# Two buffers in turn for the sums and for the result rows in the last part of a graph kernel

## The diff under test

The buffer SG becomes a pair that the groups use in turn, with a semaphore for each. The result rows are written to A for even groups and to B for odd ones, again with a semaphore for the stores of each. The loops of SyncE, GpSimd, ScalarE and VectorE over the groups are written out, so that buffers are chosen when the program is built; TensorE's loop stays. Waits are added that keep rstd and the statistics (GpSimd waits for ScalarE's scaling of the group before) and the shift's inputs (VectorE waits for the shift of the group before) whole.

```diff
-        SG = in_space(0, TABLES, SPAN)
+        SG = [in_space(b * TABLES * SPAN, TABLES, SPAN) for b in range(2)]
...
-        sums_in = sem("sums_in")
+        sums_in = [sem(f"sums_in{b}") for b in range(2)]
         sums_used = sem("sums_used")
-        out_stored = sem("out_stored")
+        out_stored = [sem(f"out_stored{b}") for b in range(2)]
...
             def load_sums(g):
-                sp.wait_ge(sums_used, g)
+                if g >= 2:
+                    sp.wait_ge(sums_used, g - 1)
                 for t in range(TABLES):
                     rows = sums_d[t][0:NODES, :].rearrange("(b p) d -> p b d", p=P)
-                    sp.dma_start(SG[:, t, :].rearrange("p (a b) -> p a b", b=P),
-                                 rows[:, ds(g * GROUP, GROUP), :]).then_inc(sums_in, 16)
-
-            load_sums(0)
-            with sp.Fori(1, GROUPS) as g:
+                    sp.dma_start(SG[g % 2][:, t, :].rearrange("p (a b) -> p a b", b=P),
+                                 rows[:, g * GROUP:(g + 1) * GROUP, :]).then_inc(sums_in[g % 2], 16)
+
+            for g in range(GROUPS):
                 load_sums(g)
-            sp.wait_ge(out_stored, 16 * GROUPS)
+            for b in range(2):
+                sp.wait_ge(out_stored[b], 16 * len(range(b, GROUPS, 2)))
...
-            with pool.Fori(0, GROUPS) as g:
+            for g in range(GROUPS):
+                if g >= 1:
+                    pool.wait_ge(t_ready[4], g)
                 rsqrt(5, g, 0)
                 shifts(5, g, g, 0)
...
             def finish(g):
-                normalise(A, A, 5, g, 0).then_inc(t_ready[4], 1)
+                rows = (A, B)[g % 2]
+                normalise(rows, rows, 5, g, 0).then_inc(t_ready[4], 1)
                 act.wait_ge(t_ready[4], g + 1)
-                act.dma_start(out.rearrange("(b p) d -> p b d", p=P)[:, ds(g * GROUP, GROUP), :], A[:]
-                              ).then_inc(out_stored, 16)
+                act.dma_start(out.rearrange("(b p) d -> p b d", p=P)[:, g * GROUP:(g + 1) * GROUP, :], rows[:]
+                              ).then_inc(out_stored[g % 2], 16)
 
             evacuate_last(0)
-            with act.Fori(0, GROUPS - 1) as g:
+            for g in range(GROUPS - 1):
                 evacuate_last(g + 1)
                 finish(g)
             finish(GROUPS - 1)
...
             def mean_rows(g):
 
-                dve.wait_ge(sums_in, g * (16 * TABLES) + 16 * TABLES)
-                nc.vector.tensor_reduce(S1, SG.rearrange("p t n -> p n t"), axis=AX.X, op=ALU.add
+                dve.wait_ge(sums_in[g % 2], (g // 2 + 1) * (16 * TABLES))
+                nc.vector.tensor_reduce(S1, SG[g % 2].rearrange("p t n -> p n t"), axis=AX.X, op=ALU.add
                                         ).then_inc(sums_used, 1)
...
             def result(g):
                 dve.wait_ge(product[4], g + 1)
-                dve.wait_ge(out_stored, g * 16)
-                nc.vector.tensor_tensor(A[:], D, x_group(g), ALU.add).then_inc(product_read[4], 1)
+                if g >= 2:
+                    dve.wait_ge(out_stored[g % 2], g // 2 * 16)
+                rows = (A, B)[g % 2]
+                nc.vector.tensor_tensor(rows[:], D, x_group(g), ALU.add).then_inc(product_read[4], 1)
                 dve.wait_ge(product_read[4], g + 1)
-                statistics(5, A[:], 0, True)
+                if g >= 1:
+                    dve.wait_ge(shift_ready[5], g)
+                statistics(5, rows[:], 0, True)
 
             mean_rows(0)
-            with dve.Fori(0, GROUPS - 1) as g:
-                step.enter(g, 2)
+            for g in range(GROUPS - 1):
                 mean_rows(g + 1)
                 result(g)
-                step.leave(GROUPS - 1)
             result(GROUPS - 1)
```

## The program it belongs to

```python
def _L3_gnn_ref(x, W, edge_src, edge_dst, edge_val):
    msgs = edge_val[:, None] * x[edge_dst]
    h1 = jax.ops.segment_sum(msgs, edge_src, num_segments=n)
    degree = jax.ops.segment_sum(edge_val, edge_src, num_segments=n)
    h1 = h1 / (degree[:, None] + 1e-06)
    return jnp.concatenate([x, h1], axis=1) @ W
...
x = _layernorm(x + _L3_gnn_ref(x, L3_gnn_W, src, dst, edge_weight), axis=-1)
```

## Baseline

| | |
|---|---|
| median of 3 runs | 6497.35 us (6470.69 to 6503.04) |
| profiled execution: its time | 6483.55 us |
| profiled execution: its span | 6481.4 us |
| mean granted TensorE clock | 0.649 |
| busy: GpSimd / TensorE / VectorE / ScalarE | 4522.0 / 4044.2 / 2965.2 / 1006.2 us |
| first load of sums issued | 6361.50 us |
| first result's addition starts (L1140) | 6384.52 us |
| last result's addition starts | 6470.00 us |

### Its profile

How to read it: one execution, slowest core, us unless ns; L and a number is a source line. 1 busy time by engine, 2 the same in 40 slices (tenths; PEclk the granted TensorE clock), 3 DMA queues, 4 the chain that set the end, 5 groups by cost and what they waited for, 6 DMA issues and landing times.

```text
span 6481.4 us, 88485 instructions
## 1 busy us (share of the span) xinstructions
PE 4044.2 (62%) x21054; PEld 3386.2 (52%) x21106; DVE 2965.2 (46%) x6658; ACT 1006.2 (16%) x3007; POOL 4522.0 (70%) x4226
## 2 busy tenths in 40 slices
PE   3343435566666555555556888888876666666663
PEld 3333334456666543333335888888644445444553
DVE  5555554455555555555564555555651111111113
ACT  2222222000000000000002111111232222222222
POOL 7777774477777757777764777777238888888882
PEclk6565565565555666555657999999975555555556
DMA  3111111211111111111113555554125555555543
GB/s 92 52 52 52 52 52 37 100 51 51 51 51 52 51 55 52 52 52 52 53 44 108 153 149 154 149 152 149 46 43 72 71 72 71 72 71 71 72 68 89
DMA packets 553405, 484.66 MB, mean 75 GB/s; under 512 B 100697, under 2 KB 479961, under 8 KB 553378
## 3 DMA queue, kind: packets, MB, share of 16 engines
q0 software_dynamic: 226304, 272.90, 20.9%
q1 hardware_dynamic: 316370, 198.41, 10.5%
q10 hardware_dynamic: 10704, 13.04, 0.5%
HBM read 399.56 MB, written 84.39 MB: 75 GB/s over the span
## 4 chain that ended last, share of the span: by engine, by line
DMA 26%; PE 19%; POOL 19%; issue 16%; DVE 2%; ACT 1%; ACTq 0%; POOLq 0%; DVEq 0%; SPq 0%
DMA sums<-R,RX 16%; POOL space L450 14%; DMA space<-table,IX 7%; PE ps L1211 7%; POOL sums L514 4%; PE ps L1285 2%; PE ps L1286 2%; DMA space<-table_p,IX 2%; PE ps L1295 2%; PE ps L1304 2%; PE ps L1284 2%; PE ps L1272 1%; POOL rstd L465 1%; DMA out_x<-A 1%; PE ps L1223 0%
## 5 line engine op out<-in xcount | busy, mean ns | idle before, releaser
L450 POOL DMA_INDIRECT space<-table,IX x1664 | 1580.5, 950 | 616.1 <-issue 531.3
L1211 PE MATMUL ps<-space 128*128 128x128 f32 x4992 | 1162.8, 427 | 1220.5 <-DMA space<-table,IX 618.5
L1211 PEld LDWEIGHTS ps<-space 128*128 128x128 f32 x4992 | 1078.5, 328 | 1298.0 <-ACT space L561 614.7
L514 POOL DMA_INDIRECT sums<-R,RX x832 | 1286.8, 1547 | 274.7 <-issue 202.3
L862 DVE TENSOR_TENSOR acc<-acc,ps 128x128 f32 x2496 | 715.2, 287 | 1011.1 <-PE ps L1211 759.7
L450 POOL DMA_INDIRECT space<-table_p,IX x832 | 786.1, 945 | 318.3 <-issue 265.7
L450 POOL DMA_INDIRECT space<-in_x,IX x832 | 789.3, 949 | 270.9 <-issue 265.6
L1384 PE MATMUL ps<-Mw,ET 128*128 128x128 f32 x1664 | 428.3, 438 | 489.3 <-ACT Mw L718 489.3
L1114 DVE TENSOR_TENSOR ET<-ps,srcF 128x512 f32<-128x512 f32 x208 | 143.8, 691 | 1176.8 <-PE ps L1384 1176.8
L1384 PEld LDWEIGHTS ps<-Mw,ET 128*128 128x128 f32 x1664 | 368.0, 325 | 549.3 <-ACT Mw L718 410.4
L538 ACT COPY IX<-srcI 128x8 int32 (+1 forms) x424 | 82.3, 195 | 2880.9 <-DMA space<-table,IX 2076.7
(11 more groups left out here) (170 smaller groups left out, 5831.2 us busy)
## 6 DMA issues: line engine op xcount, KB each, us to landing
space<-in_edge_attr_t SPq DMA_DIRECT2D x104, 512.0 KB
space<-table_q SPq DMA_DIRECT2D x832, 64.0 KB
space<-table_x SPq DMA_DIRECT2D x832, 64.0 KB
space<-table,IX POOLq DMA_INDIRECT x1664, 2.5
space<-in_x,IX POOLq DMA_INDIRECT x832, 2.5
space<-table_p,IX POOLq DMA_INDIRECT x832
sums<-R,RX POOLq DMA_INDIRECT x832, 3.3
sums<-zeros ACTq DMA_DIRECT2D x30, 320.0 KB, 3.7
```

The source lines that it names most:

```text
L450: pool.indirect_dma_start(G[b][:, j, :], None, table, bass.IndirectOffsetOnAxis(ap=IX[b][:, j:j + 1].bitcast(u32), axis=0),).then_inc(gath ...
L514: pool.indirect_dma_start(sums_d[table], bass.IndirectOffsetOnAxis(ap=RX[q % 2][:, j:j + 1].bitcast(u32), axis=0), R[q % 2][:, j, :], None ...
L1211: last = mm(bank(2 * b, 2)[:, j * P:(j + 1) * P], rows[:, j, :], O[b][:, j, :], start=True, stop=True)
```

## A guess before measuring

The prediction took TensorE's transposes, products and ScalarE's copies to bound each period once the store left: six periods of 10.5 us instead of 85.5 us save 22.5 us, net about -21 us of 6497, giving 6475 us, between 6453 and 6494 us.

## Timing with the edit

Run time went down by 0.66%.

| | before | after |
|---|---|---|
| median | 6494.92 us (5 runs, 6470.69 to 6503.04) | 6447.13 us (5 runs, 6438.87 to 6455.20) |
| ratio after to before | | 0.9934, 95% interval 0.9911 to 0.9956 |
| profiled execution: its span | 6481.4 us | 6445.3 us |
| first load of sums issued | 6361.50 us | 6360.31 us |
| first addition starts | 6384.52 us | 6384.08 us |

The kernel is 0.7% faster. The medians differ by 47.8 us, and the interval holds 29 to 58 us. In the two traces 34.9 us of it lie in the last part: the six periods between the seven additions took 85.5 us and take 49.7 us, and the two ends of the part hardly moved (23.0 to 23.8 us ahead of the first addition, 11.4 to 11.5 us behind the last).

The account below looks back on a forecast made before the run.

Parts of the forecast that it names:

- The store ends each period: In the part after the final scatter, each addition waits for the result store: 7.1 us beside loads, 2.8 us without.
- The second sums buffer gives little alone: Loads of sums two groups ahead in the last part: little gain alone, since after group 1 loads no longer ended waits.
- a ring around TensorE: TensorE's transposes and products plus ScalarE's copies bind next between additions: 10.5 us a group, 8 us at fast clock.
- VectorE at 9.1 us: VectorE's need per group in the last part: 8.3 us busy, about 9.1 us with handoffs, just under TensorE's limit.
- TensorE's share of the ring: Per group in the last part: 8.5 us of transposes and products, mostly at slow clock; some 5 us at fast clock.
- DMA needs 9.8 us a group: Loads and stores in the last part: 1.83 MB a group over 16 engines at 188 GB/s, close behind VectorE.
- The ends of the part: Around the seven additions: first result stays near 6384 us, and 11.4 us behind the last addition stays.
- The loops written out cost and gain the same: Seven groups written out in the last part: less loop handling against more instruction fetching, 1 us each, cancelling.
- the forecast's way to a slower kernel: In the last part, load and store contention plus written-out code stalls eat the gain, giving 6505 us; slower: chance 0.03.
- The sum of 21 us off: Whole kernel: net about -21 us of 6497, or 0.3%, mainly from six shorter periods between additions saving 22.5 us.

## Looking back

### Why the prediction was wrong

The main cause of the gain is that the wait for the store of the result rows left the chain, with the load of the sums kept out of it at the same time: the six periods between the additions fell from 85.5 to 49.7 us, and from the first load to the end the last part fell from 119.9 to 85.0 us. The kernel went from 6494.92 to 6447.13 us, ratio 0.9934 (0.9911 to 0.9956).

- **The store ends each period, 7.1 us beside loads and 2.8 us without them.** Right, and shown: with only the sums in two buffers the store stayed the last wait in every period, in three of them at 6.6 to 6.9 us and then at 2.75 us, and 79.6 us passed between the first and the last addition.
- **The second sums buffer gives little alone.** Right as it stands: the loops alone written out gave 82.3 us between the additions, with the sums buffer added 79.6 us, in one trace each. But the prediction did not say what it is worth beside the row buffers. With the rows alone in two buffers the load became the last wait and the additions spanned 61.6 us; with both pairs 49.7 us. So it is worth 2.7 us alone and 11.9 us with the other.
- **What binds next is a ring around TensorE (transposes, ScalarE's two copies, products), 10.5 us a group at a mixed clock, in all six periods.** This step failed. Five periods took 8.55 us and the last, which has no reduction beside it, 7.00 us. VectorE sets the five: it is busy for 8.13 us and loses 0.4 us between its instructions. Without its copy of 0.63 us four of the five went to 8.01 us, while TensorE's work stayed the same. The prediction had put VectorE at 9.1 us, second to TensorE; it was first, at 8.55 us. The ring was the shorter one: at the fast clock it took 7.00 us, as the last period shows. The prediction had put 8 us for that, with about 1 us of handoffs, which came to some 0.1 us.
- **TensorE's share of the ring stays as the old periods show it, with the granted clock at 0.71 to 0.86.** This is the term that was mis-sized most. It was read from periods in which TensorE waited for the store. TensorE was busy for 7.7 to 8.6 us in each of the first five of them; after the change it was 4.82 us in the first and 5.14 us in the others, with the clock at 1.00 in all six periods. When the changed kernel ran again, one period had a clock of 0.80, inside the range that the prediction took, and still took 8.55 us. So what binds next would not have been the ring even then.

  A mean clock also counts the time in which TensorE does nothing (the stretch behind the last addition has a clock of 0.70 and no TensorE work), so its busy time is the better measure. From the first transpose to the last product, a group took 7.0 us with 5.14 us of TensorE's work, 8.3 us with 6.50 us (that one period), 10.2 us with 8.42 us (a period with only the rows in two buffers), and 11.4 us in the first group after the change, wholly at 1.2 GHz. Had TensorE's work stayed at 7.7 to 8.6 us, the ring would by these figures have been about 9.6 to 10.5 us and the six periods 8 to 13 us longer. That is an estimate, beside the 13.3 us by which six periods of 10.5 us overshoot the 49.7 us.

  No run held the clock down alone, so the link from shorter waits to the faster clock is read from traces, not isolated. It is not strict either: before, TensorE waited 4.9 to 5.9 us for the addition in four periods, with clocks of 0.71 to 0.74; in the repeat the clock fell to 0.80 after waits of no more than 2.0 us, as long as those in periods that stayed at 1.00. The Trainium skill, TensorE: Matmul & The Clock Gate, section What's actually happening, says that a gate passes half or all of the clock by how busy TensorE has recently been. The granted clocks of the kernels before and after agree in direction; the dip in the repeat is not explained by the waits beside it.
- **DMA needs 9.8 us a group, at 188 GB/s.** Too long as well, and it would have kept the periods above 8.55 us. The 188 GB/s were the mean of a period in which the DMA engines were busy for 0.67 of the time; after the change the same 1.83 MB a group went through in 8.55 us at 215 GB/s, and no transfer ended a wait between the additions.
- **The ends of the part stay.** Right: 23.0 became 23.8 us and 11.4 became 11.5 us.
- **The loops written out cost and gain the same.** Near enough: alone they went with 3.2 us less between the additions, 2.9 us of it in the landings of the stores, and the ratio was 0.9991 (0.9976 to 1.0005). The stalls from written-out code and from contention, the forecast's way to a slower kernel, did not come: no period exceeded 8.55 us, at 215 GB/s.
- **The sum of 21 us off and the range, 6453 to 6494 us.** The last part gave 35 us, for the reasons above. With 35 us off, the time would have been about 6460 us, inside the range. The measured 47.8 us hold some 13 us more; timed again, the whole change gave 6453.49 against 6485.97 us, ratio 0.9946 (0.9928 to 0.9965), or 23 to 47 us, so most of the 13 us are likely spread, which is chance and no part of the mechanism. The first load of the sums was issued anywhere from 6358 to 6387 us in seven traces whose work up to there is the same, and the range left too little room on the fast side for that.

### What to carry to other kernels

When a wait leaves a chain, work out every other ring (the steps that must follow each other before the next group can go the same way) again with the values that they will have then, and TensorE's with both clocks: a clock read while it waited is that of the old kernel. Add up each engine's work per period too, with the gaps that the trace shows between its instructions; here the highest sum was the next limit. A transfer rate read from a period in which the DMA engines stood idle for a third of the time is no limit either. A buffer that gives nothing alone can be what keeps the next wait out, so pairs are to be priced together.

### What the runs showed of the hardware

- A store of 448 KB from ScalarE's queue landed in 2.7 to 3.0 us with no loads beside it and in 5.6 to 7.4 us where it shared its time with loads of 1,344 KB from SyncE's queue; one issued 0.3 us ahead of its loads took 3.8 us. The Trainium skill, DMA: Bandwidth & Descriptors, section Issuing engines are not separate DMA queues, says that transfers from different issuers share the same 16 DMA engines and interleave; the landing times agree.
- Loads and stores together ran at up to 215 GB/s in a period after the change, and at 229 GB/s where VectorE's copy was left out, without ending a wait between the additions. With the rows alone in two buffers the load ended five of VectorE's waits at 126 to 191 GB/s, with the DMA engines busy for 0.47 to 0.69 of the time: there the load could only be issued when the reduction before it had ended.
- TensorE's clock changed from period to period in the kernel with the rows alone in two buffers (1.00, 0.88, 0.81, 0.80, 0.57, 1.00) while its work was the same, and its busy time per group went from 4.96 to 8.42 us with it:

```profile
6395.18:6404.80 9.62, 4.96 (x42) 4.53 (x41) 8.21 (x21) 4.52 (x9) 1.71 (x2) 1.00 0.47 126
...
6439.43:6449.81 10.38, 8.42 (x42) 7.83 (x42) 8.21 (x21) 4.52 (x9) 1.68 (x2) 0.57 0.54 148
```

In the second of these the products stood in the chain of waits; in the first they did not.

- TensorE's clock dipped once in the whole change run again, to 0.80 for one period, after waits of no more than 2.0 us. In the first trace of the same kernel, with waits of the same length, it stayed at 1.00 in all six periods.
